# Attention's norm and the second feed-forward's first norm are issued inside the stages ahead of them

## The diff under test

The whole-stage waits at the two entries go. Three of attention's four quarters are loaded, summed, normalized and transposed in step 4 of the first feed-forward: the sums on ScalarE after its last casts, the norms on VectorE around its evictions, the loads and turns in SyncE's program between the loads of w2. Attention's projection and value weights are loaded there as well. The last quarter's result stays on chip and is normalized from there. The first projections and eight groups of value matmuls use four banks in turn, ahead of the last quarter's projections; the loop of the first pass carries three value matmuls a step, before four. Memsets of two of three head buffers go from VectorE to GpSimd. In the output product the tiles run in another order, eight residual tiles have room (before four), the first four results stay on chip, and the second feed-forward's first norm is taken from them by all engines between the additions; its halo rows and first weights are loaded there. In the first feed-forward, the turns of the first norm are issued behind the weight loads, before between them.

```diff
     # SyncE, first feed-forward, start
             for k in range(32):
                 w1_chunk_load(k)
-                if k == 10:
-                    halo_turn()
-                if 18 <= k < 30 and k % 3 == 0:
-                    ln_turn(0, (k - 18) // 3)
             for k in range(4):
                 w2_abs_load(k)
+            halo_turn(sp, 0)
+            for tt in range(4):
+                ln_turn(sp, 0, 0, tt)
...
     # SyncE, step loop (first half's k, second half's hc)
+                if f == 0 and s == 4:
+                    if k in (0, 4):
+                        a_loads(sp, k // 4)
+                    if 25 <= k < 29:
+                        a_turn(sp, k - 25)
+                    if k == 29:
+                        a_loads(sp, 2)
...
+                if f == 0 and s == 4 and hc > 15 and hc % 2 == 0:
+                    a_turn(sp, hc // 2 - 4)
...
     # VectorE, step 4
                 for hp in range(8, 16):
                     quant(p, hp)
+                if f == 0:
+                    a_var(dve, 0)
+                    a_apply(dve, 0)
+                    a_var(dve, 1)
+                    a_apply(dve, 1)
                 evict(p, 0)
+                if f == 0:
+                    a_var(dve, 2)
+                    a_apply(dve, 2)
...
             evict(p, 1)
     # ScalarE, step 4
                 for hp in range(8, 16):
                     cast(p, hp)
+                if f == 0:
+                    for w in range(3):
+                        for tt in range(4):
+                            a_sums(act, 4 * w + tt)
+                        a_rstd(act, w)
...
     # GpSimd, end of the first feed-forward
+        if f == 0:
+            a_load_wqk(pool, 0)
+            a_load_wqk(pool, 1)
+            a_load_wv(pool)
...
+    def a_apply(dve, w):
...
+        for tt in range(4):
+            if w > 0:
+                dve.wait_ge(S.a_lt[tt], 16 * w)
+            dve.tensor_scalar(AB.xnb[tt][:, :], AB.xt[4 * w + tt],
+                              lc(4)[:, tt:tt + 1], lc(5)[:, tt:tt + 1],
+                              ALU.mult, ALU.add).then_inc(S.as_v, 1)
+    def a_load_wv(pool):
+        pool.wait_ge(S.qz_v, n_pair(0, 3, 15))
+        for dc in range(DC):
+            pool.dma_start(AB.wv[:, dc * D:(dc + 1) * D],
+                           wqkvT.ap()[dc * 128:(dc + 1) * 128, 2 * D:3 * D]
+                           ).then_inc(S.a_wv, 16)
...
     # TensorE, attention
-        attn_enter(pe)
+        for n in range(48):
+            proj(0, n)
         for n in range(64):
+            vproj(n)
+        for n in range(48, 64):
             proj(0, n)
...
         for g in range(64):
             pass1(0, 2 * g)
-            vproj(4 * g)
-            vproj(4 * g + 1)
+            vproj(64 + 3 * g)
             pass1(0, 2 * g + 1)
-            vproj(4 * g + 2)
-            vproj(4 * g + 3)
+            vproj(65 + 3 * g)
+            vproj(66 + 3 * g)
             proj_step(1, g)
...
     # ScalarE, attention
-        attn_enter(act)
-        for w in range(4):
-            for tt in range(4):
-                ln_sums(4 * w + tt)
-            ln_rstd(w)
-            if w > 0:
-                proj(0, 2 * w - 2)
-                proj(0, 2 * w - 1)
+        for tt in range(4):
+            a_sums(act, 12 + tt)
+        a_rstd(act, 3)
+        for k in range(6):
+            proj(0, k)
+        for k in range(8):
+            vproj(k)
         proj(0, 6)
         proj(0, 7)
...
     # output product: SyncE
+        for j in range(16):
+            ti = A_TILES[j]
+            sp.wait_ge(S.op_v, 2 * j + 2)
+            sp.dma_start(xb_d.ap()[ti * 128:(ti + 1) * 128, :], a_res(j)
+                         ).then_inc(S.a_st[j % 4], 16)
+            if j >= 5 and j + 3 < 16:
+                res_load(j + 3)
+            if j == 10:
+                ffn_early_sp(sp)
...
     # output product: VectorE, after the addition of half tile n
+            if n == 13:
+                ffn_early_dve(dve, 0)
+            if n == 25:
+                ffn_early_dve(dve, 1)
...
     # output product: ScalarE, GpSimd
+        ffn_early_act(act)
...
+        for j in range(16):
+            add_bias(j)
+            if j == 9:
+                ffn_early_pool(pool)
...
     # second feed-forward, SyncE
-            ffn_enter(sp)
-            ln_load(0)
-            halo_load()
-            for g in range(4):
-                w1_load(0, g)
-            halo_turn()
             for tt in range(4):
-                ln_turn(0, tt)
+                ln_turn(sp, 1, 0, tt)
+            halo_turn(sp, 1)
             ln_load(1)
```

More of the change, by code:

```diff
@@ L269, in f_dst, with n_xt, x_stored, ln_turn @@
         return xa if f == 0 else xc
-    def ffn_enter(eng):
-        for j in range(4):
-            eng.wait_ge(S.a_st[j], 64)
+    def n_xt(P):
+        return 16 * (P + 1) if P < 4 else 16 * P
+    def x_stored(eng, j):
+        for z in range(4):
+            n = (j - z) // 4 + 1
+            if n > 0:
+                eng.wait_ge(S.a_st[z], 16 * n)
+    def ln_turn(sp, f, q, tt):
+        P = 4 * f + q
+        if tt == 0 and q >= 2:
+            sp.wait_ge(S.w1_p, n_w1(f, q - 2, 31))
+        sp.wait_ge(S.lq_a, 8 * P + 2 * tt + 2)
+        sp.dma_start_transpose(
+            v3(FB.xsc[q % 2][:, :], DC)[:, :, tt * 128:(tt + 1) * 128],
+            FB.xqb[tt % 2][:, :]).then_inc(S.lt[tt], 16)
+    def halo_load(sp, f):
+        if f == 0:
+            sp.dma_start(FB.hx, xh_in.ap()).then_inc(S.xh, 16)
+            return
+        x_stored(sp, 8)
+        for b in range(3):
+            r0 = b * QT + QT - 2
+            sp.dma_start(FB.hx[4 * b:4 * b + 4, :],
+                         xb_d.ap()[r0:r0 + 4, :]).then_inc(S.xh, 16)
+        sp.dma_start(FB.hx[12:16, :], xb_d.ap()[0:4, :]).then_inc(S.xh, 16)
+    def halo_turn(sp, f):
+        sp.wait_ge(S.h_a, 4 * f + 4)
+        sp.dma_start_transpose(v3(FB.xsh[:, :], DC), FB.hb
+                               ).then_inc(S.ht, 16)
+    def w1_load(sp, f, q, g):
+        G = 16 * (4 * f + q) + g
+        if G >= 4:
+            sp.wait_ge(S.w1_p, 2 * (G - 4) + 2)
+        if G == 64:
+            sp.wait_ge(S.pj_p, 64)
+        if f == 0 and q == 1:
+            sp.wait_ge(S.w1st[g % 4], 16 * (g // 4 + 1))
+            if g < 4:
+                sp.wait_ge(S.w1st[g], 64)
+        sp.dma_start(FB.w1r[G % 4][:, :], wq1.ap()[g]
+                     ).then_inc(S.w1[G % 4], 16)
+    def ffn_early_sp(sp):
+        halo_load(sp, 1)
+        for g in range(4):
+            w1_load(sp, 1, 0, g)
     def ffn_sp(sp, f):
@@ L283, in ln_load @@
                     sp.wait_ge(S.lq_a, 8 * (P - 1) + 2 * tt + 1)
+                if P == 5 and tt == 0:
+                    x_stored(sp, 15)
                 r0 = q * QT + tt * 128
@@ L286, in ln_load @@
                              ).then_inc(S.xt[tt], 16)
[L288 to L312, removed]
         def w1_chunk_load(k):
@@ L477, in ffn_sp @@
         if f == 0:
-            out_store(3, 1)
+            for half in range(2):
+                sp.wait_ge(S.o_v, n_o(0, 3, half, 3))
+                sp.dma_start(rows(xa, 3, half),
+                             v3(AB.xta[:, :], 4)[:, :, half * 512:
+                                                 (half + 1) * 512]
+                             ).then_inc(S.st[half], 16)
     def ffn_pe(pe, f):
@@ L608, in ffn_pe, with halo_dve, nxt @@
                     chain_bc(s)
+    def halo_dve(dve, f):
+        hst = FB.hst
+        b0 = 12 * f
+        c = lambda k: hst[:, k:k + 1]
+        def nxt(n):
+            dve.wait_ge(S.h_v, b0 + n)
+        dve.wait_ge(S.h_a, 4 * f + 1)
+        dve.tensor_scalar(c(2), c(0), 1.0 / D, None, ALU.mult
+                          ).then_inc(S.h_v, 1)
+        nxt(1)
+        dve.tensor_scalar(FB.hx, FB.hx, c(2), None, ALU.subtract
+                          ).then_inc(S.h_v, 1)
+        dve.tensor_tensor(c(3), c(2), c(2), ALU.mult
+                          ).then_inc(S.h_v, 1)
+        nxt(3)
+        dve.scalar_tensor_tensor(c(3), c(1), 1.0 / D, c(3), ALU.mult,
+                                 ALU.subtract).then_inc(S.h_v, 1)
+        nxt(4)
+        dve.tensor_scalar(c(3), c(3), EPS, None, ALU.add
+                          ).then_inc(S.h_v, 1)
+        nxt(5)
+        dve.reciprocal(c(4), c(3)).then_inc(S.h_v, 1)
+        dve.tensor_reduce(c(6), FB.hx, axis=AX.X, op=ALU.max,
+                          apply_absolute_value=True).then_inc(S.h_v, 1)
+        dve.wait_ge(S.h_a, 4 * f + 2)
+        nxt(7)
+        dve.tensor_tensor(c(6), c(6), c(5), ALU.mult
+                          ).then_inc(S.h_v, 1)
+        nxt(8)
+        dve.tensor_scalar(c(6), c(6), 1e-5, None, ALU.max
+                          ).then_inc(S.h_v, 1)
+        nxt(9)
+        dve.tensor_scalar(c(7), c(6), 1.0 / 127.0, None, ALU.mult
+                          ).then_inc(S.h_v, 1)
+        dve.reciprocal(c(8), c(6)).then_inc(S.h_v, 1)
+        nxt(11)
```

(199 more changed lines are left out.)

557 lines of the change are left out of this document (232 added, 325 removed).

## What the kernel has to compute

```python
x = x + 0.5 * _L0_ffn_ref(_layernorm(x), w1, conv_w, conv_b, w2)   # feed-forward 1
x = x + _L0_attn_ref(_layernorm(x), W_qkv, W_o, b_o)               # attention, 16 heads of 64
x = x + 0.5 * _L0_ffn_ref(_layernorm(x), w1, conv_w, conv_b, w2)   # feed-forward 2, same weights
...                                                                # layer 1

# _L0_ffn_ref, width 1024, hidden 4096
h = bit_linear(x, w1)              # x quantized by row (its largest magnitude), w1 to -1, 0, 1
h = depthwise_conv1d(h, conv_w, conv_b)     # over the tokens, three taps
return bit_linear(silu(h), w2)

# _L0_attn_ref
q, k, v = heads(x @ W_qkv.T)
out = softmax(q @ k.T / 8) @ v
return out @ W_o.T + b_o
```

## Baseline

| what | before |
|---|---|
| time, median of 3 runs | 3069.43 us (3066.54 to 3075.32) |
| the profiled execution's own time | 3069.16 us |
| its span, slowest core | 3067.6 us |
| busy: TensorE, VectorE, ScalarE, GpSimd | 79%, 60%, 55%, 11% |
| first feed-forward's last matmul ends | 757.3 us |
| attention's first projection matmul starts | 816.2 us |
| output product: first wait ends, last matmul ends | 1820.9 us, 1878.7 us |
| the sums of one tile of a norm on ScalarE (sum and sum of squares, with read-outs) | 2.28 us |
| DMA transpose of the last normalized tile of a quarter, issue to landing | 3.4 us |
| GpSimd: bias added to one residual tile; one tile of a norm centred | 2.35 us; 2.9 us |

### Its profile

How to read it: one execution, slowest core, us unless ns; L and a number is a source line. 1 busy time by engine, 2 the same in 40 slices (tenths; PEclk the granted TensorE clock), 3 DMA queues, 4 the chain that set the end, 5 groups by cost and what they waited for, 6 DMA issues and landing times.

```text
span 3067.6 us, 38405 instructions; the slowest of 8 cores (3049.8 to 3067.6 us)
## 1 busy us (share of the span) xinstructions
PE 2434.1 (79%) x10996; PEld 1047.6 (34%) x10996; DVE 1852.6 (60%) x2779; ACT 1685.1 (55%) x2108; POOL 326.6 (11%) x271
## 2 busy tenths in 40 slices
PE   0547687998169999999999864367778999998998
PEld 0212233443024444444443322123333344443443
DVE  3786657772548787877788411377666752445434
ACT  4887656561423666666667740666565653244442
POOL 1101001000100001010100023111010002112111
PEclk9888889999579999999999987689899999999999
DMA  7665551424821011011101227331234373423332
GB/s 233 201 188 174 160 178 52 138 69 125 195 36 21 8 32 32 22 22 29 29 8 25 39 76 201 89 115 57 79 120 123 97 219 77 73 50 63 71 76 83
DMA packets 262104, 282.79 MB, mean 92 GB/s; under 512 B 173264, under 2 KB 176720, under 8 KB 261904
## 3 DMA queue, kind: packets, MB, share of 16 engines
q1 hardware_dynamic: 231760, 256.20, 29.4%
q0 software_dynamic: 29392, 23.80, 4.9%
q10 hardware_dynamic: 752, 0.33, 0.1%
HBM read 210.80 MB, written 39.98 MB: 82 GB/s over the span
## 4 chain that ended last, share of the span: by engine, by line
PE 51%; DVE 15%; issue 12%; ACT 10%; DMA 8%; POOL 2%; SPq 1%; ACTq 0%; DVEq 0%; POOLq 0%
PE fb L553 9%; PE aups L1439 8%; PE apps L1490 6%; PE asps L1476 6%; PE lb L2231 6%; DVE fbig L757 4%; PE ajps L1413 4%; PE lb L2253 3%; PE fb L510 3%; ACT fbig L1064 3%; DVE amx L1593 2%; DMA xbd<-alnb 2%; DVE fy L852 2%; PE asps L1457 2%; PE lb L2181 2%
## 5 line engine op out<-in xcount | busy, mean ns | idle before, releaser
L1593 DVE TENSOR_REDUCE amx<-aups 128x1 f32<-128x512 f32 x1024 | 663.0, 687 | 178.5 <-PE aups L1439 174.8
L510 PE MATMUL fb<-fxsc,fw1r 128*128 128x512 bf16 x2048 | 540.4, 406 | 144.6 <-DVE fbig L761 102.4
L1718 ACT ACTIVATE aet<-asps 128x1024 bf16<-128x1024 f32 x512 | 521.1, 1024 | 218.6 <-PE asps L1476 217.0
L553 PE MATMUL fb<-fbig 128*128 128x512 fp8e4 x2048 | 496.3, 390 | 63.0 <-DVE fw2x L748 36.6
L1439 PE MATMUL aups<-ahd 128*128 128x512 bf16 x1024 | 353.9, 378 | 40.0 <-DMA ahd<-aqkb 13.1
L510 PEld LDWEIGHTS fb<-fxsc,fw1r 128*128 128x128 fp8e4 x2048 | 204.1, 102 | 432.7 <-issue 240.8
L1490 PE MATMUL apps<-aet,avt 128*65 128x512 bf16 x1024 | 303.5, 377 | 17.4 <-ACT aet L1718 11.3
L553 PEld LDWEIGHTS fb<-fbig 128*128 128x128 bf16 x2048 | 203.3, 100 | 328.9 <-issue 110.7
L757 DVE SCALAR_TENSOR_TENSOR fbig<-fb,cw2sb,fbig 128x511 f32<-128x511 f32 x256 | 191.1, 747 | 189.8 <-ACT fbig L1064 188.9
L1476 PE MATMUL asps<-ahd 128*128 128x512 bf16 x1024 | 303.1, 379 | 0.8 <-ACT avt L1710 0.8
L1413 PE MATMUL ajps<-axln,awqk 128*128 128x512 bf16 x512 | 190.5, 410 | 83.4 <-DMA axln<-alnb 72.2
(11 more groups left out here) (213 smaller groups left out, 2482.3 us busy)
## 6 DMA issues: line engine op xcount, KB each, us to landing
fw2f<-w2h SPq DMA_DIRECT2D x64, 512.0 KB, 4.6
fbig<-wq SPq DMA_DIRECT2D x120, 256.0 KB, 3.1
fw1r<-wq SPq DMA_DIRECT2D x112, 256.0 KB, 2.8
fbig<-w1h SPq DMA_DIRECT2D x32, 512.0 KB, 9.2
fxt<-x SPq DMA_DIRECT2D x16, 512.0 KB, 12.6
fbig<-x SPq DMA_DIRECT2D x8, 1024.0 KB, 7.7
xa<-fbig SPq DMA_DIRECT2D x8, 1024.0 KB, 5.2
aao<-xa SPq DMA_DIRECT2D x16, 512.0 KB, 7.0
```

The source lines that it names most:

```text
L510: m = pe.matmul(ps[:, :], sl[:, o + dc * 128:o + (dc + 1) * 128], xr[:, dc * 512:(dc + 1) * 512], start=(dc == 0), stop=(dc == DC - 1))
L553: m = pe.matmul(FB.bank[4 + tt][:, :], FB.xi2[:, hc * 512 + tt * 128: hc * 512 + (tt + 1) * 128], FB.w2r[H % 4][:, (hc % 4) * 512: (hc % 4 ...
L1593: dve.tensor_reduce(AB.mx[t % 2][:, c:c + 1], AB.ups[hh][:, :], axis=AX.X, op=ALU.max).then_inc(S.p1_v, 1)
L1718: act.activation(AB.et[g % 3][:, :], AB.sps[g % 2][:, :], AF.Exp, scale=0.125).then_inc(S.ex_a, 1)
```

## On the chip

Run time went down by 3.4%.

The changed kernel took 2979.0 us (median of 4 runs, 2968.62 to 3146.89) beside 3072.38 us of the kernel before: a ratio of 0.9662, 95% interval 0.9568 to 0.9755. In some executions here the cores of one die (four of the eight) had a lower granted clock and took longer; the ratios leave these out.

A forecast was written before the change was run, and what follows sets the result against it. Both entries were taken as bound by chains of short waiting steps, not an engine. Gains of 42 (first entry), 13 (first pass) and 53 us (second entry) sum to 108, shaded to 104: 2965 us, range 2930 to 3010.

The forecast's parts named there:

- First entry, what stays behind the eviction: Between first feed-forward's last eviction and first score matmul: sums, norm, transposes, projections, value groups and copy remain, about 50 of 122.5 us.
- First entry, the delay ahead of it: First feed-forward's last step: VectorE's two quarter norms, their input sharing DMA with value weights, make the eviction about 30 us late.
- the case of a slower kernel: First feed-forward's last step: norm loads, turns and value weights starve w2 pieces; it ends 130 us late, 3090 us; chance 0.05.
- The net of the first entry: First feed-forward into attention: 122.5 us less 50 still behind the eviction and 30 of delay, a gain of about 42 us.
- First pass: Attention's first pass: 64 of 256 value matmuls leave the 100 us loop, gaining 13 us until VectorE limits it.
- Second entry: Output product into second feed-forward: additions end near 1886, first hidden matmul starts near 1908, a gain of 53 us.
- the tail behind them: After the output product's last addition: two quantizations with their transposes and the halo's chain remain, some 22 us.
- The reason given for the first part: Output product: eight residual buffers end the alternation of store and load, so additions end near 1886 instead of 1897.7.
- the shading by 4: Whole kernel: the summed gain of 108 us is lowered to 104 for shared bandwidth.

## Afterwards

### Why the prediction was right, and where it was not

**The main cause.** The kernel is faster because the chains of short steps at two stage entries were cut. From the first feed-forward's last eviction to the first score matmul it went from 122.2 to 41.5 us; 37.3 us of that were given back ahead of the eviction, so the first pass starts 43.4 us earlier. From the output product's first matmul to the second feed-forward's first, it went from 160.2 to 105.7 us, 54.5 us. 43.4 and 54.5 are 97.9 us, and the second feed-forward starts 97.8 us earlier: what lies between the two, the first pass's loop (7.9 us won) and the rest of attention (8.0 us lost), cancels. At the end 94.8 us are left. With the old entry of the second feed-forward put back (its first norm, halo rows and first weights behind all the stores), that stretch grew by 26.6 us; with the memsets alone put back ahead of the last quarter's norm, the first one grew by 37.2 us. The norms of the first entry, moved into the stage ahead, were not put back alone.

**First entry, what stays behind the eviction.** Forecast about 50 us, measured 41.5. The steps listed are there, but I added them up as a row: the last four tiles' sums, norm and transposes 20 us, projections and value groups with their copies 20, the copy into the head buffers 9.6. On the slowest core TensorE goes on 10.0 us behind the eviction, as soon as ScalarE is done with the sums and copies again, with groups that do not need the last norm; 23.5 us later the first piece of the copy is issued, and 6.9 us after that its last piece has landed. That piece took 5.0 us, not the 9.6 us of the kernel before.

**First entry, the delay ahead of it.** Forecast 30 us for the eviction of the last step's first half; measured 31.0 on the slowest core of each kernel, 35.6 in the median, and 37.3 for the last eviction. The size came out nearly, the mechanism was half of it. I named the norms that VectorE owes before it may empty the banks, and kept the starving of w2, the second product's weights, for the case of a slower kernel. Both happen: TensorE waited 23.5 us for w2 pieces, and the half product and the norms then ended within 3 us of each other. With the value weights asked for later, those waits fell from 22.5 to 11.0 us, the second quarter's norm ended some 11 us earlier and the last eviction came 12.0 us earlier. What lies under both is one full DMA, from 720 to 740 us at 237 to 249 GB/s and a share of 1.03 and 1.04. That the value weights were asked for by GpSimd and the w2 pieces by SyncE did not keep them apart. The Trainium skill, page "DMA: Bandwidth & Descriptors", section "Issuing engines are not separate DMA queues", says that transfers started by ScalarE, SyncE and GpSimd end up on the same 16 engines and interleave. The trace agrees: moving GpSimd's load halved the waits for SyncE's, from 22.5 to 11.0 us. The net of the first entry, 43.4 us where I had 42, came out by luck: what stays behind the eviction was forecast 8.5 us too long, the delay ahead of it 7.3 us too short.

**First pass.** Forecast 13 us, measured 7.9 (101.3 to 93.4). This is the term I sized wrong by most in proportion: 64 matmuls of 0.216 us did leave the loop, 13.8 us, but VectorE's reductions take 2.61 of every 2.78 us now, and TensorE waits for them 0.19 us in such a turn. The loop has 32 turns of four score matmuls: 6.1 us given back, which leaves 7.7 of the 13.8. The forecast named VectorE as the limit and did not price it.

**Second entry.** Forecast 53 us, measured 54.5. The additions end 13.2 us sooner after the output product's start (97.9 to 84.7), where I had 12; the tail behind them is 21.0 us in the median, where I had 22. The reason given for the first part holds in part. I wrote that eight residual buffers end the alternation of store and load; without the early norm, but with eight buffers and the new tile order, the additions end after 72.6 us, so these two together win 25 us, and the norm's work between the additions gives 12 of them back. But the alternation has not ended: two stores with the load behind each, 8.9 and 11.4 us, still stand in the chain to the last additions.

**A term that was missing.** From the second pass to the output product the changed kernel takes 8.0 us more. Eight residual tiles, asked for early so that the additions need not wait, stand in SyncE's program ahead of the last pair's small copy of maxima, and TensorE waits for that, 8.8 us on the slowest core and 2.2 to 5.8 on the others. With the loads issued behind the copy, the wait was gone and the stretch about 6 us shorter, though some 3 us were lost behind it. My sum had the additional buffers only as a gain.

**The sum.** 42 + 13 + 53 = 108, shaded to 104; measured by the same terms 43.4 + 7.9 + 54.5 - 8.0 = 97.8, and 94.8 at the end. The first pass (5 us) and the stretch with the missing copy (8 us) are 13 us, which the shading by 4 covers in part; 3 us more are lost in the second feed-forward. The forecast was 2965 us, the time 2979.0.

**Open.** What the remaining 11.0 us of waits for w2 are due to, the 4 MB of input ahead in SyncE's queue or the rate itself, was not tried. How much of the wait for the copy of maxima is due to the output projection's weights, read at the same time, stays open as well, and so do the other 2 us of that stretch. The norms of the first entry were not moved back by themselves, since the last quarter's result is written over the second quarter's input and the order of the evictions hangs on it. The moved turns at the kernel's start had no effect to see: the first hidden matmul starts at 90.4, before at 89.2.

### What to carry to other kernels

Look for the stretches where no engine is busy; at a stage's entry, count the steps that need nothing from the last tile and issue them in the stage ahead, each on the engine that idles there. Price the move at both ends: which transfers the early loads now stand in front of, in the same queue and in the same DMA engines, and which small copy on the critical chain is issued behind them. Work that hides behind a long wait becomes the chain itself when the wait is cut, so it has to move along: taking the memsets out of the way of the norms was worth 6 us in the long entry, putting them back cost 37 us in the short one.

### What the runs showed of the hardware

The same four transposes of a quarter were issued over 5.4 us with the DMA quiet (a share of 0.03) and over 14.4 us amid weight loads (1.37); a norm that was ready 20.5 us sooner moved the first score matmul by 6.4 us.

The four pieces of the copy into the head buffers landed within 3.0 to 5.0 us each where GpSimd, busy with memsets, asked for the next pair's weights only at 844.0, behind it; they took up to 9.6 us in the kernel before and 10.2 us with the memsets put back, where those weights were asked for at 870.0 and 854.0, together with the copy. That these loads slow the copy is what the three traces suggest; it was not isolated.

A memset of 2048 bf16 values takes VectorE 1.76 us on one partition and on 64 alike, and the next one starts 2.14 us after it. The Trainium skill, page "VectorE: DVE Perf Modes", section "Zero memsets can be issued as uint32 (trn2)", states one cycle for each element whatever its type, and that zeros may be written as half as many 4-byte words. The independence of the partitions agrees with that; no run here tried the wider type.
